# Moving the router logits, mask copies and the rotated queries in a one-core decoder layer

### What does this kernel compute?

```python
# attention A (self, 16 heads of 8, no mask)
scores = jnp.einsum('bihd,bjhd->bhij', q, k) * scale
weights = jax.nn.softmax(scores, axis=-1)
attn = jnp.einsum('bhij,bjhd->bhid', weights, v)
x = _layernorm(x + attn_out)
# attention B (queries from x, keys and values from the context)
q = apply_rope(q) * d ** (-0.5)
k = apply_rope(k)
# each position sees itself and earlier positions only (window 64, 64 positions)
x = _layernorm(x + xattn_out)
# mixture of experts: 8 routed, top 2, and one shared
logits = xf @ router_w
probs = jax.nn.softmax(logits, axis=-1)
topw, topi = jax.lax.top_k(probs, K)
h = jax.nn.silu(jnp.einsum('nd,edf->nef', xf, w1))
ye = jnp.einsum('nef,efd->ned', h, w2)
x = _layernorm(x + routed + shared)
```

### Which lines change?

Three moves, with no arithmetic changed:

- TensorE's 12 small matmuls of the router logits of the B unit before go from ahead of `scores(3)` to right behind the contexts of tiles 0 and 1, ahead of `scores(2)`; VectorE takes the logits ahead of the maxima of tile 2 instead of tile 3.
- Of VectorE's mask copies, which all stood ahead of slot 0, those for `q_rowsB` and `k_blockB` stay; `k_rowsB` is copied in slot 0, and `q_blockB` in two halves in slot 1. The waits on them follow.
- In slots whose unit s+2 is a B, GpSimd sums and splits the rotated queries ahead of the low part of an input (`input_lo`) and of the bias sum (`add_out_bias`), instead of behind them.

```diff
@@ -47,7 +47,7 @@
 FIRST = {"A": 0, "B": S}
 MAX_ROW = {"A": 96, "B": 112}
 STACK = {"A": 16 + 16 * 4, "B": 16 + 16 * 2}
-ZERO_FILLS = {"A": 5, "B": 4}
+ZERO_FILLS = 5
 CLEARED = 5
 
 
@@ -207,7 +207,7 @@
 
         loaded, pool_const = sem("weights_loaded"), sem("pool_const")
         first_in, wo_in, experts_in = sem("first_in"), sem("wo_in"), sem("experts_in")
-        zeroed, cleared = per_attention("zeroed"), sem("cleared")
+        zeroed, cleared, masked = {"A": sem("zeroedA")}, sem("cleared"), sem("masked")
         warm_written, ident_ready = sem("warm_written"), sem("ident_ready")
         w_hi_ready, w_split = sem("w_hi_ready"), sem("w_split")
         bias_scaled, v_bias_projected, out_bias_ready = (sem("bias_scaled"), sem("v_bias_projected"),
@@ -327,7 +327,6 @@
                     else:
                         spill(a, n, "k")
                         if n == 0:
-                            sp.wait_ge(zeroed[a], ZERO_FILLS[a])
                             sp.wait_ge(cleared, CLEARED)
                         stack_for_scores(a, n, "k")
                         spill(a, n, "q")
@@ -336,7 +335,7 @@
                     stack_for_t(*v, "k")
                 if w and a == "A":
                     if n == 0:
-                        sp.wait_ge(zeroed[a], ZERO_FILLS[a])
+                        sp.wait_ge(zeroed["A"], ZERO_FILLS)
                     stack_for_scores(a, n, "q")
                     if n not in BY_SCALAR:
                         stack_for_scores(a, n, "k")
@@ -427,12 +426,12 @@
                 done = normed_at(s)
                 if w and w[0] == "B":
                     rope_sum_and_lo(w[1], "k", 1)
+                if w and w[0] == "B":
+                    rope_sum_and_lo(w[1], "q", 2)
                 if after:
                     input_lo(*after)
                 if before and before[0] == "A":
                     add_out_bias(before[1])
-                if w and w[0] == "B":
-                    rope_sum_and_lo(w[1], "q", 2)
                 if done is not None:
                     norm_rows(done, "C", moe[:, done % 2], moe[:, done % 2])
                 if u and u[0] == "A":
@@ -565,8 +564,10 @@
                 if t == 0:
                     pe.wait_ge(scores_stacked[a], STACK[a] * (n + 1))
                     if n == 0:
-                        pe.wait_ge(zeroed[a], ZERO_FILLS[a])
-                        if a == "B":
+                        if a == "A":
+                            pe.wait_ge(zeroed["A"], ZERO_FILLS)
+                        else:
+                            pe.wait_ge(masked, 2)
                             pe.wait_ge(cleared, CLEARED)
                 for half in range(2):
                     to = next_bank("vector", ("scores", a, n, t, half), max_ready[a], 8 * n + 2 * t + half + 1)
@@ -585,6 +586,8 @@
             def t_scores(a, n, t):
                 if t == 0:
                     pe.wait_ge(t_stacked[a], STACK[a] * (n + 1))
+                    if (a, n) == ("B", 0):
+                        pe.wait_ge(masked, 5)
                     pe.wait_ge(max_stacked[a], 16 * (n + 1))
                 for half in range(2):
                     to = next_bank("scalar", ("t", a, n, t, half), probs_ready[a], 8 * n + 2 * t + half + 1)
@@ -725,7 +728,9 @@
                         if t == 2:
                             context(*u, 0)
                             context(*u, 1)
-                    if t == 3 and before and before[0] == "B":
+                        if t == 2 and before and before[0] == "B":
+                            logits(before[1])
+                    if not u and t == 2 and before and before[0] == "B":
                         logits(before[1])
                     if v:
                         scores(*v, t)
@@ -796,8 +801,9 @@
             def place_v(a, n):
                 act.wait_ge(v_written[a], n + 1)
                 if n == 0:
-                    act.wait_ge(zeroed[a], ZERO_FILLS[a])
-                    if a == "B":
+                    if a == "A":
+                        act.wait_ge(zeroed["A"], ZERO_FILLS)
+                    else:
                         act.wait_ge(cleared, CLEARED)
                 else:
                     act.wait_ge(probs_used[a], 4 * n)
@@ -1142,6 +1148,19 @@
                     if piece == 4:
                         add_expert(k, 3)
 
+            def place_masks(rows, kind):
+                dve.tensor_copy(rows, masks[:, kind:kind + 1, :].to_broadcast([S, rows.shape[1], S]))\
+                   .then_inc(masked, 1)
+
+
+            def masks_for_t(part):
+                if part == 0:
+                    place_masks(k_rows["B"][0:S].rearrange("p c (b s) -> p (c b) s", s=S), 0)
+                    return
+                dve.wait_ge(cleared, 1)
+                block = q_block["B"][0:S, part - 1]
+                place_masks(block.rearrange("p x (b s) -> p (x b) s", s=S), 2)
+
             def slot(s):
                 u, v, w = unit(s), unit(s + 1), unit(s + 2)
                 before = unit(s - 1)
@@ -1168,12 +1187,16 @@
                     router_gates(before[1])
                 if u:
                     normalise(*u)
+                if s in (0, 1):
+                    masks_for_t(s)
                 add_experts(s, 1)
                 add_experts(s, 2)
                 if u:
                     add_residual(*u)
                 if s == 0:
                     sum_out_bias()
+                if s == 1:
+                    masks_for_t(2)
                 add_experts(s, 3)
                 add_experts(s, 4)
 
@@ -1181,10 +1204,6 @@
                 dve.scalar_tensor_tensor(out=w16[:, 1, first:last, :], in0=raw, scalar=W_SCALE,
                                          in1=w16[:, 0, first:last, :], op0=ALU.mult, op1=ALU.subtract)\
                    .then_inc(w_split, 1)
-
-            def place_masks(rows, kind):
-                dve.tensor_copy(rows, masks[:, kind:kind + 1, :].to_broadcast([S, rows.shape[1], S]))\
-                   .then_inc(zeroed["B"], 1)
 
             def sum_out_bias():
                 dve.wait_ge(v_bias_projected, 1)
@@ -1208,9 +1227,6 @@
             weight_lo(raw_b[:, W_QB:W_1], W_QB, W_1)
             place_masks(q_rows["B"][0:S].rearrange("p c (b s) -> p (c b) s", s=S), 0)
             place_masks(k_block["B"][0:S].rearrange("p c x (b s) -> p (c x b) s", s=S), 1)
-            place_masks(k_rows["B"][0:S].rearrange("p c (b s) -> p (c b) s", s=S), 0)
-            dve.wait_ge(cleared, 1)
-            place_masks(q_block["B"][0:S].rearrange("p c x (b s) -> p (c x b) s", s=S), 2)
             dve.wait_ge(bias_scaled, 1)
             slot(0)
             slot(1)
```

### What did one profiled run look like?

One profiled execution on the slowest core, in us unless ns is written; L12 is line 12 of the kernel. 1 busy time (PEld: TensorE's weight loads), 2 busy tenths in 40 slices (PEclk: granted clock), 3 DMA queues, 4 the chain that ended last, 5 costly groups with the idle time before them and its releaser, 6 DMA issues.

```text
span 436.7 us, 15845 instructions
## 1 busy us (share of the span) xinstructions
PE 373.0 (85%) x6628; PEld 277.7 (64%) x6628; DVE 335.2 (77%) x934; ACT 222.3 (51%) x400; POOL 172.7 (40%) x167
## 2 busy tenths in 40 slices
PE   3445887778779999999999999999989999897891
PEld 1113756556557677768777777777767788675671
DVE  5599473767557869986998789968998699498883
ACT  3313245535345566556765657574645576715430
POOL 8494172608310714272245424453536150221122
PEclk9966998999889999999999999999999999999997
DMA  6682466944774168335833473339231804000001
GB/s 195 190 251 96 118 232 171 194 128 129 136 191 118 39 139 202 92 109 140 168 104 119 127 149 104 114 113 148 85 99 46 176 19 87 4 2 0 26 1 48
DMA packets 26582, 50.33 MB, mean 115 GB/s; under 512 B 3984, under 2 KB 17296, under 8 KB 24976
## 3 DMA queue, kind: packets, MB, share of 16 engines
q1 hardware_dynamic: 26160, 48.51, 43.5%
q10 hardware_dynamic: 352, 0.82, 0.6%
HBM read 34.37 MB, written 14.68 MB: 112 GB/s over the span
## 4 chain that ended last, share of the span: by engine, by line
PE 50%; DVE 30%; POOL 5%; DMA 5%; issue 5%; ACT 2%; SPq 2%; POOLq 0%; DVEq 0%; ACTq 0%
PE bank L668 10%; PE bank L559 10%; DVE moe L1114 6%; PE bank L605 6%; PE bank L615 5%; PE bank L636 4%; PE bank L495 4%; PE bank L497 3%; PE bank L496 3%; DVE neg_maxB L1002 3%; DMA q_rowsB<-scratch_qB 3%; DVE inv_den L1009 2%; DVE stats L1025 2%; PE bank L550 2%; DVE roped L982 1%
## 5 line engine op out<-in xcount | busy, mean ns | idle before, releaser
L841 ACT ACTIVATE probs<-bank 128x512 f32<-128x512 f32 x128 | 69.5, 596 | 56.1 <-PE bank L559 54.9
L1114 DVE SCALAR_TENSOR_TENSOR moe<-bank,gate,moe 128x128 f32<-128x128 f32 x256 | 71.9, 343 | 12.7 <-PE bank L668 11.5
L668 PEld LDWEIGHTS bank<-w,act_h 128*128 128x128 f32 x576 | 72.2, 191 | 11.5 <-ACT act_h L861 5.1
L861 ACT ACTIVATE act_h<-bank 128x512 f32<-128x512 f32 x72 | 41.4, 591 | 72.2 <-PE bank L497 72.0
L668 PE MATMUL bank<-w,act_h 128*128 128x128 f32 x576 | 75.4, 278 | 2.9 <-ACT act_h L861 2.8
L1002 DVE TENSOR_REDUCE neg_maxA<-bank 128x8 f16<-128x512 f32 x64 | 40.3, 684 | 16.3 <-PE bank L559 16.3
L1002 DVE TENSOR_REDUCE neg_maxB<-bank 128x8 f16<-128x512 f32 x64 | 40.9, 689 | 10.6 <-PE bank L559 10.6
L615 PE MATMUL bank<-probs,den_ones 128*32 128x128 f32 x1024 | 41.2, 276 | 0.1
L405 POOL TENSOR_TENSOR veps<-mean_varA,eps 128x4 f32<-128x4 f32 x8 | 2.8, 345 | 84.1 <-DVE mean_varA L1028 84.1
L636 PE MATMUL bank<-wo,ctx_s 128*64 128x128 f32 x512 | 33.1, 284 | 2.4 <-DVE ctx_s L1018 2.4
L495 PE MATMUL bank<-x2t,w 128*128 128x512 f16 x84 | 33.0, 392 | 2.1 <-ACT v_blockA L806 1.4
(11 more groups left out here) (171 smaller groups left out, 812.2 us busy)
## 6 DMA issues: line engine op xcount, KB each, us to landing
q_rowsA<-scratch_qA SPq DMA_DIRECT2D x8, 384.0 KB
q_blockA<-scratch_qA SPq DMA_DIRECT2D x32, 96.0 KB
k_rowsA<-scratch_kA SPq DMA_DIRECT2D x8, 384.0 KB
k_blockB<-scratch_kB SPq DMA_DIRECT2D x16, 192.0 KB
q_rowsB<-scratch_qB SPq DMA_DIRECT2D x8, 384.0 KB
q_blockB<-scratch_qB SPq DMA_DIRECT2D x16, 192.0 KB
k_rowsB<-scratch_kB SPq DMA_DIRECT2D x8, 384.0 KB
k_blockA<-scratch_kA SPq DMA_DIRECT2D x24, 96.0 KB
```

Source lines behind the costliest of these rows:

```text
L668: mm = pe.matmul(to[:, t * P:(t + 1) * P], source[:, t * P:(t + 1) * P], w2[:, e, :], start=True, stop=True)
L841: act.activation(probs[:, (TILES * s + t) % RING, half * 512:half * 512 + 512], place["t", a, n, t, half][:, :], ACT.Exp, scale=SCALE)\
L861: act.activation(act_h[:, index % 4, :], place["h", n, e][:, :], ACT.Silu, scale=1 / W_SCALE).then_inc(silu_ready, 1)
L1114: ins = dve.scalar_tensor_tensor(out=moe[:, n % 2, t, :], in0=place["expert", n, e][:, t * P:(t + 1) * P], scalar=gate[:, n % 2, t, column ...
```

### What were the times without the change?

| what | value |
|---|---|
| time, median of 3 runs | 441.52 us (440.43 to 443.27) |
| time of the profiled execution | 438.69 us |
| its span in the profile | 436.7 us, granted TensorE clock 0.962 |
| TensorE matmul busy | 373.0 us (85%) |
| VectorE busy | 335.2 us (77%) |
| ScalarE busy | 222.3 us (51%) |
| GpSimd busy | 172.7 us (40%) |
| chain that ended last | PE 50%, DVE 30%, POOL 5%, DMA 5%, issue 5% |

### Did it help?

Change in run time: +0.99%.

The changed kernel took 445.98 us (median of 14 runs, 444.10 to 448.76), the kernel before 442.76 us beside it (14 runs, 438.59 to 443.90). The ratio is 1.0099, with a 95% interval from 1.0073 to 1.0125: slower by 1%, where 436.0 us had been forecast. The ratios leave out runs in a slower state that some executions fall into, and they can differ a little from the quotient of the two medians, which is 1.0073 here. The profiled execution of the changed kernel took 447.65 us, with a span of 445.5 us.

The account below looks back on a forecast made before the run. The prediction took VectorE to bound the kernel in the fill of the pipeline, with mask copies on the chain of waits. Its terms 3.4 + 1.5 + 0.6 = 5.5 us saved gave 436.0 us, range 432.5 to 440.5.

Parts of the forecast that it names:

- GpSimd waits for the rotation anyway: In steady slots, GpSimd's query sum ahead of the input's low part and bias sum was to gain nothing.
- The early query sum in the slot of the fill: On GpSimd at 106.85 us, the query sum, on the chain of waits, moved ahead of the bias sum: 1.5 us saved.
- The masks: In the pipeline's fill, two mask copies moved later: A1's first maxima 4.7 us earlier, 3.4 us net after copies return.
- The logits: Router logits moved ahead of tile 2's maxima: 0.1 us in each of 8 slots, about 0.6 us in all.
- The way to the other side: Logit operations stay 0.98 us, hold the last scores' bank: TensorE loses 7 us, giving 443.6 us; slower by over 1%: chance 0.06.

### Why was the prediction wrong?

The forecast was 436.0 us, 5.5 us faster than before; the kernel became 1% slower, 445.98 against 442.76 us (ratio 1.0099).

**The main cause, and the step that failed.** The prediction took the new order on GpSimd as a saving of 1.5 us in one slot and as nothing in the steady slots, "GpSimd waits for the rotation anyway". That order alone made the kernel 1.9% slower, about 8.3 us. The other two terms, masks and logits, came to 4.0 us in the sum and to 1.0%, about 4.4 us, when measured together. On GpSimd the prediction looked at what was brought forward and not at what was pushed back. The input's low part and the bias sum, which had filled GpSimd's wait for the rotation, now run after the query split, at the same time as VectorE's `inv_hi` and `inv_lo` (the high and low part of the softmax's inverse denominators). In a steady slot that projects a B unit these two small operations went from 0.23 and 0.29 us to 0.91 and 1.25 us, over the whole kernel they took 10.1 us more, and they stand on the path: TensorE's matmuls wait for `inv_lo` 18.0 us in all where they waited 7.6. With the new GpSimd order alone the kernel took 449.11 us against 439.93 for the kernel before on the same chip (ratio 1.0189); with the whole change but GpSimd's order of before it took 436.58 us (ratio 0.9899); the product of the two ratios, 1.0086, lies within the interval of the whole change. And with the whole change and a wait that keeps the two GpSimd operations off that pair it took 437.35 us (ratio 0.9951), the pair at 0.23 and 0.29 us again, so it is the overlap and not the lateness of these two that costs.

The Trainium skill, in "SBUF — State Buffer", section "Who interferes with whom", states that a VectorE instruction with two SBUF inputs contends with a GpSimd instruction that reads SBUF, that a cast in a 2-port mode contends too, and that whichever comes first has the shared ports for its whole instruction. By that rule the trace agrees: `inv_lo` has two SBUF inputs and ended 0.14 us after GpSimd's bias sum, 1.25 us long in place of 0.29; what was left of it after the bias sum is less than the 0.29 us that it takes alone. That `inv_hi`, a cast, was in such a mode is not seen in any run; its 0.91 us and its end 0.08 us after GpSimd's `xt` are.

The kernel before already showed the price: in one slot its `inv_lo` took 1.12 us, at 109.18, beside GpSimd's query split (108.91 to 110.15); with the logits alone moved it was `inv_hi` that took 1.22 us in that slot (109.65) beside the same split. And the prediction itself named the logit operation of 0.98 us "beside GpSimd's subtraction". It applied this to the operation that the diff moved on VectorE, not to those that it moved on GpSimd.

**The early query sum in the slot of the fill: 1.5 us forecast, about 0.2 us arrived at the transfer.** GpSimd's sum started at 105.66 us in the changed kernel, where it had started at 106.85. With the new order alone the low part went out to scratch at 108.79 us, 1.4 us earlier than at 110.18, but the read-back of the query rows started at 112.72 against 112.92. In the chain of waits of that kernel, 106 to 120 us (start us, us, what), the transfer has eaten it:

```profile
108.79 3.86 DMA scratch_qB<-split_qB
...
112.72 5.34 DMA q_rowsB<-scratch_qB
```

The write took 3.86 us there and 2.68 us before. Why it took longer is open: the same write took 2.23 us with masks and logits moved and GpSimd's order of before, and 3.09 us in the whole change with the wait, one execution of each. In the changed kernel itself this transfer is not on the chain of waits at all; the chain passes there through `inv_hi` (0.91 us), `inv_lo` (1.26 us) and the output projection, so the new order had put its own cost in front of what it was to save.

**The masks: 3.4 us forecast, about 3.9 us measured, though no run moved them alone.** The prediction gave 4.7 us at the first row maxima of unit A1, in the fill, less 1 to 1.5 us for the last copy, 3.4 us net. With masks and logits moved, GpSimd's order of before, the kernel took 436.58 us, and with the logits alone 440.47 us, so 3.9 us lie between; the intervals of the two ratios (0.9826 to 0.9973, 0.9958 to 1.0031) overlap a little, so the size is rough. In the changed kernel itself these maxima started 3.8 us earlier (36.19 against 39.99 us) and not 4.7, because their scores came 0.9 us later (35.51 against 34.60). The last mask copy took 1.19 us, ahead of maxima whose scores had begun at 77.85.

None of the 3.8 us was left at the reciprocal of slot 2 (90.61 against 90.34 us), while the profile of the kernel with GpSimd's order of before had 2.9 us left there (87.40). This can't all be put down to GpSimd's order. At the reciprocal of slot 0 (46.33 and 44.17 us), ahead of everything that this order changes, the two executions were already 2.2 us apart, and their granted clock over the first 30 us was 0.73 and 1.00. Over the next two slots they parted by another 1.1 us: `inv_lo` took 1.14 against 0.29 us, which is the main cause again, and the output projection of A1 took 3.43 us at a granted clock of 0.50 (TensorE's lower level, 1.2 GHz) against 1.97 us at 1.00 (2.4 GHz); in the kernel before it took 3.10 us, with a granted clock of 0.76 from 70 to 75 us. Ahead of it TensorE's matmuls had stood idle for 2.48 us until the stretched `inv_lo` was ready, against 1.63 us in the other two. In the six profiles the projection took 3.43 and 3.68 us in the two kernels whose `inv_lo` was stretched there, and 1.97 to 3.10 us in the four others. Whether the lower clock comes from the stretch can't be told from one profile of each.

**The logits: next to nothing was forecast, nothing was measured.** The forecast gain was 0.6 us in all (0.1 us in each of 8 slots makes 0.8 us; the sum went by 0.6); with the move alone the kernel took 440.47 against 439.93 us, ratio 0.9995 (0.9958 to 1.0031). The reason given was the right one: the reciprocal waits for TensorE's last denominators.

**The way to the other side was misplaced.** The prediction gave 443.6 us for a slower kernel, by a logit operation that would stay long and hold a bank. That operation got short (0.98 to 0.19 us), and TensorE's wait for the bank, priced at 0.9 us a slot, was 0.30 us for the matmul, where the kernel before shows none.

### What carries over to other kernels?

Moving one operation ahead on an engine pushes others back, and those have to be priced at their new place too: what runs on the other engines at that time, above all on VectorE for a move on GpSimd. Here the slack in which two GpSimd operations had stood was worth more than an earlier result, and one wait more, which delayed them still further, moved the ratio from 1.0099 to 0.9951. In the trace, look for the same small instruction with two lengths (0.29 and 1.12 us) before moving anything on GpSimd: the longer one names the price of an overlap.

### What was not expected of the hardware?

- The stretching goes both ways. In the changed kernel's timeline of all engines, 66 to 82 us, GpSimd's `veps`, 128x4 elements and 0.20 us in most other places, takes 2.49 us; it spans VectorE's mask copy and the weight split behind it, and ends at 80.33, 0.06 us after the split does. In the kernel before, beside the weight split alone, it took 1.35 us:

```profile
77.68 1.19 DVE L1152 COPY q_blockB<-masks 64x4096 f16<-64x4096 f16 x1
77.84 2.49 POOL L404 TENSOR_TENSOR veps<-mean_varA,eps 128x4 f32<-128x4 f32 x1 [8.98 <-DVE mean_varA L1034]
...
78.79 1.48 DVE L1204 SCALAR_TENSOR_TENSOR w<-act_h,w 128x1280 f16<-128x1280 f32 x1
```

- The f16 mask copy of 64x4096 elements took 1.21 us where GpSimd was idle (49.27 us in the changed kernel), and 4.61 us in the kernel before, where GpSimd cleared a buffer beside it (28.96 to 34.50 us); it ended 1.08 us after the clearing did. So most of the 8.6 us of the two mask copies that were moved (4.61 and 3.96 us) was waiting and not copying: the three copies that replaced them took 1.21 + 1.21 + 1.19 = 3.6 us.
- VectorE's maxima, with their input in PSUM, were not stretched by GpSimd: two took 1.28 us beside GpSimd's query sum at 198.66 us, as they did elsewhere.
